# Token lists of both expert mixtures: digit tables by pairs of blocks, two operand buffers, 16 by 16 digits in the second mixture

**Profiler page.** One profiled execution on the slowest core, in us unless ns is written; L12 is line 12 of the kernel. 1 busy time (PEld: TensorE's weight loads), 2 busy tenths in 40 slices (PEclk: granted clock), 3 DMA queues, 4 the chain that ended last, 5 costly groups with the idle time before them and its releaser, 6 DMA issues. The chain is left out here.

```text
span 2375.2 us, 71605 instructions
## 1 busy us (share of the span) xinstructions
PE 1916.9 (81%) x29614; PEld 1287.6 (54%) x29614; DVE 1354.7 (57%) x2835; ACT 1177.2 (50%) x1640; POOL 1172.8 (49%) x1049
## 2 busy tenths in 40 slices
PE   5888889998669759999998238999989999956475
PEld 2555566666468545666665114555555555536354
DVE  3777765545377646666666136777754444427542
ACT  2777776666334314544445116666656666511121
POOL 4455544534125424888888526777763333202023
PEclk9999998868559958988889659999999999855556
DMA  5444444434231112333333353333344333342122
GB/s 162 137 150 140 144 146 123 135 103 141 64 70 29 43 45 66 67 67 67 65 68 55 30 129 98 122 118 123 123 119 115 117 118 117 91 119 73 24 47 32
DMA packets 224879, 225.62 MB, mean 95 GB/s; under 512 B 61712, under 2 KB 171072, under 8 KB 224576
## 3 DMA queue, kind: packets, MB, share of 16 engines
q1 hardware_dynamic: 199232, 201.62, 28.6%
q0 software_dynamic: 25344, 19.62, 6.3%
HBM read 143.13 MB, written 78.42 MB: 93 GB/s over the span
## 5 line engine op out<-in xcount | busy, mean ns | idle before, releaser
L477 DVE TENSOR_REDUCE A_row_max<-A_ps_ring 128x8 bf16<-128x1024 f32 (+1 forms) x512 | 516.6, 1009 | 320.3 <-PE A_ps_ring L563 317.1
L378 ACT ACTIVATE A_probs<-A_ps_ring 128x1024 f32<-128x1024 f32 (+1 forms) x512 | 524.8, 1025 | 314.5 <-PE A_ps_ring L642 311.2
L660 PE MATMUL A_ps_o<-A_probs,A_v_ones 128*32 128x128 f32 (+1 forms) x8192 | 356.8, 296 | 16.8 <-POOL A_probs L365 15.5
L1492 POOL DMA_INDIRECT M_experts_rows<-table,M_experts_index x144 | 167.9, 1166 | 180.5 <-DMA M_experts_index<-list 137.8
L1506 POOL DMA_INDIRECT acc<-M_experts_res,M_experts_index x128 | 222.3, 1737 | 67.4 <-issue 42.0
L660 PEld LDWEIGHTS A_ps_o<-A_probs,A_v_ones 128*32 128x32 f32 (+1 forms) x8192 | 206.1, 115 | 79.2 <-POOL A_probs L365 18.1
L1784 PE MATMUL M_experts_ps_l<-M_experts_valued,M_experts_hot_hi 128*64 128x128 f16 x768 | 182.1, 405 | 53.6 <-ACT M_experts_valued L1560 29.4
L578 PE MATMUL A_ps_ring<-A_q_parts,A_k_parts 32*128 32x128 f16 x4096 | 217.7, 227 | 0.0
L642 PE MATMUL A_ps_ring<-A_max_rows,sel 32*128 32x128 bf16 x4096 | 214.0, 225 | 0.0
L563 PE MATMUL A_ps_ring<-A_k_parts,A_q_parts 32*128 32x128 f16 (+1 forms) x4096 | 192.4, 214 | 23.0 <-ACT A_probs L378 19.3
L563 PEld LDWEIGHTS A_ps_ring<-A_k_parts,A_q_parts 32*128 32x128 f16 x4096 | 114.0, 96 | 154.5 <-issue 132.8
(11 more groups left out here) (229 smaller groups left out, 3993.0 us busy)
## 6 DMA issues: line engine op xcount, KB each, us to landing
A_q_parts<-parts_q SPq DMA_DIRECT2D x128, 256.0 KB, 3.2
parts_q<-A_q_both SPq DMA_DIRECT2D x64, 256.0 KB, 2.3
A_k_parts<-parts_k SPq DMA_DIRECT2D x64, 256.0 KB, 3.3
numerators<-A_raw SPq DMA_DIRECT2D x64, 256.0 KB
A_outT<-numerators SPq DMA_DIRECT2D x64, 256.0 KB, 3.2
A_outT<-reciprocals SPq DMA_DIRECT2D x64, 256.0 KB, 3.2
A_k_parts<-parts_k SPq DMA_DIRECT2D x64, 154.0 KB, 2.8
parts_k<-A_k_both SPq DMA_DIRECT2D x32, 256.0 KB, 3.4
```

Of the source, the lines that this page charges most:

```text
L378: nc.scalar.activation(probs[0:nk, n % 4, :], ring[0:nk, (2 * s) % 3].rearrange("p j n -> p (j n)"), ACT.Exp, scale=scale).then_inc(exp_do ...
L477: nc.vector.tensor_reduce(row_max[:, b % 2, 2 * half:2 * half + 2, 0:4], ring[:, (2 * s + 1) % 3, :, 0:4 * nk].rearrange("p j (g k) -> p j ...
L660: ins = mm(ps_o[32 * g:32 * g + VW, j * P:(j + 1) * P], v_ones[0:nk, q % 3, r, 4 * j + g, :], probs[0:nk, n % 4, (4 * jj + g) * P:(4 * jj ...
L1492: nc.gpsimd.indirect_dma_start(out=rows[:, q, t, :], out_offset=None, in_=table, in_offset=bass.IndirectOffsetOnAxis(ap=index[:, e, at:at ...
```

**Timings so far.**

- median of 3 runs: 2380.09 us (2375.18 to 2383.11)
- profiled execution: 2376.96 us, span 2375.2 us
- granted TensorE clock, mean: 0.835 of full speed
- busy over the span: PE 81%, DVE 57%, ACT 50%, POOL 49%
- first mixture, first list matmul to last scatter issued: 849.6 to about 1340 us
- second mixture, first digit to the end: 2217.3 to 2375.2 us

**Reference program.**

```python
# layer 0: 16 experts, each takes its C = 1024 best tokens
topk_weight, topk_idx = jax.lax.top_k(scores, C)
xg = flat_x[topk_idx]
h = jax.nn.gelu(xg @ Wg) * (xg @ Wu)          # per expert
flat_out = zeros.at[topk_idx.reshape(-1)].add(h @ Wd * topk_weight)
...
# layer 1: 8 experts, each token goes to 2, at most 80 tokens of a group per expert
pos = cumsum(mask_kt, axis=1) * mask_kt - 1.0   # slot of the token in the expert's list
expert_in = einsum('gtec,gth->egch', dispatch, x)
h = relu(einsum('egch,ehf->egcf', expert_in, wi))
y = einsum('gtec,egch->gth', combine, einsum('egcf,efh->egch', h, wo))
```

**Patch.** The tables `hot_hi`, `hot_lo` and `valued` had the block innermost (the digits of one block 64 fp16 values apart). Now blocks are taken in pairs (`C` = 32 pairs), with the digit next and the block of the pair innermost, so that the digits of one block are 2 fp16 values apart. `hot_hi` and `valued` have two buffers, by the pair of experts, and the waits on `list_made` go back one pair more. The constant `digit` is kept for 2 blocks and broadcast. In the second mixture, whose list has 256 slots, digits are 16 by 16 where they were 8 by 32 in a table padded to 32 by 32: its matmuls have 32 weight columns and 64 moving columns (64 and 128 before), and the clearing of `hot_hi` falls away. VectorE reads both lists of a pair in one instruction instead of two. The digits of the second pair are compared before the list of the first is read, and the cutting of the first expert's weights comes later on ScalarE and VectorE. The diff, cut only in unchanged lines:

```diff
     N = n_exp * HALVES
     NR = lead + 1
     n_rows = table.shape[0]
-    n_hi = n_t * P // 32
+    n_lo = 32 if n_t * P == 1024 else 16
+    n_hi = n_t * P // n_lo
+    C = B // 2
     n_pair = n_exp // 2
     first_pairs, built_at, listed_at, read_at = plan
...
         part = sb("part", [P, n_exp, B], I32)
         hi = sb("hi", [P, n_exp, B], F16)
         lo = sb("lo", [P, n_exp, B], F16)
-        hot_hi = sb("hot_hi", [P, 2, 32, B], F16)
-        hot_lo = sb("hot_lo", [P, 2, 32, B], F16)
-        valued = sb("valued", [P, 2, 2, 32, B], F16)
-        listed = sb("listed", [64, 2, 32])
-        empty = sb("empty", [64, 2, 32]) if fill else None
-        token = sb("token", [64, 2, 32], I32)
+        hot_hi = sb("hot_hi", [P, 2, C, 2, n_hi, 2], F16)
+        hot_lo = sb("hot_lo", [P, 2, C, n_lo, 2], F16)
+        valued = sb("valued", [P, 2, C, 2, 2, n_lo, 2], F16)
+        listed = sb("listed", [2 * n_hi, 2, n_lo])
+        empty = sb("empty", [2 * n_hi, 2, n_lo]) if fill else None
+        token = sb("token", [2 * n_hi, 2, 2, n_lo], I32)
         index = sb("index", [P, n_exp, n_t], I32)
         weight = sb("weight", [P, NR, nh])
         rows = sb("rows", [P, NR, nh, row])
...
         hid = sb("hid", [P, 2, n_col]) if gated else None
         hid_hi, hid_lo = (sb(f"hid_{x}", [P, 2, CK, n_col], F16) for x in ("hi", "lo"))
         res = sb("res", [P, NR, nh, D])
-        ps_l = a.ps(f"{name}_ps_l", [64, 512])
+        ps_l = a.ps(f"{name}_ps_l", [2 * n_hi, 512])
         ps_t = a.ps(f"{name}_ps_t", [P, 512])
         ps_g = a.ps(f"{name}_ps_g", [P, 2, 512])
         ps_u = a.ps(f"{name}_ps_u", [P, 2, 512]) if gated else None
         ps_d = a.ps(f"{name}_ps_d", [P, 2, 512])
         digits_done = sem("digits_done")
         hot_done, row_done, list_made = sem("hot_done"), sem("row_done"), sem("list_made")
-        cleared = sem("cleared")
         list_read, empty_done = sem("list_read"), sem("empty_done")
         token_done, token_stored = sem("token_done"), sem("token_stored")
         index_in = [sem(f"index_in{j}") for j in range(n_pair)]
...
             def _(sp):
                 def tokens(j):
-                    sp.wait_ge(token_done, 2 * j + 2)
+                    sp.wait_ge(token_done, j + 1)
                     for g in range(2):
-                        sp.dma_start(scratch[2 * j + g].rearrange("(h l) -> h l", l=32), token[32 * g:32 * g + n_hi, j % 2, :]
+                        sp.dma_start(scratch[2 * j + g].rearrange("(h l) -> h l", l=n_lo), token[n_hi * g:n_hi * g + n_hi, j % 2, g, :]
                                      ).then_inc(token_stored, 16)
                     sp.wait_ge(token_stored, 32 * (j + 1))
                     sp.dma_start(index[:, 2 * j:2 * j + 2, :], scratch[2 * j:2 * j + 2].rearrange("e (p t) -> p e t", t=n_t)
...
                 def rows_of(j):
                     for g in range(2):
                         act.wait_ge(hot_done, 4 * j + 2 * g + 1)
-                        if j >= 1:
-                            act.wait_ge(list_made, j)
-                        nc.scalar.activation(valued[:, g, 0], hot_lo[:, g], ACT.Copy, scale=w["row_no"][:, 0:1]).then_inc(row_done, 1)
+                        if j >= 2:
+                            act.wait_ge(list_made, j - 1)
+                        nc.scalar.activation(valued[:, j % 2, :, g, 0], hot_lo[:, g], ACT.Copy, scale=w["row_no"][:, 0:1]).then_inc(row_done, 1)
                 for j in range(first_pairs):
                     rows_of(j)
-                    if j == 0:
-                        cut_in(0)
+                cut_in(0)
                 cut_rows(0)
                 for m in range(N):
                     for ch in range(CK + 1):
...
                 def digits(es):
                     k = 4 * (es.start > 0)
-                    nc.vector.tensor_scalar(part[:, es], pos[:, es], 5, None, ALU.arith_shift_right).then_inc(digits_done, 1)
+                    nc.vector.tensor_scalar(part[:, es], pos[:, es], 5 if n_lo == 32 else 4, None, ALU.arith_shift_right).then_inc(digits_done, 1)
                     dve.wait_ge(digits_done, k + 1)
                     nc.vector.tensor_copy(hi[:, es], part[:, es]).then_inc(digits_done, 1)
                     dve.wait_ge(digits_done, k + 2)
-                    nc.vector.tensor_scalar(part[:, es], pos[:, es], 31, None, ALU.bitwise_and).then_inc(digits_done, 1)
+                    nc.vector.tensor_scalar(part[:, es], pos[:, es], n_lo - 1, None, ALU.bitwise_and).then_inc(digits_done, 1)
                     dve.wait_ge(digits_done, k + 3)
                     nc.vector.tensor_copy(lo[:, es], part[:, es]).then_inc(digits_done, 1)
...
                     e = 2 * j + g
                     if op == 0:
                         dve.wait_ge(digits_done, 4 if e == 0 else 8)
+                        if j >= 2:
+                            dve.wait_ge(list_made, j - 1)
+                    over = lambda t, n: t[:, e, :].rearrange("p (c n k) -> p c n k", n=1, k=2).to_broadcast([P, C, n, 2])
+                    table = lambda n: w["digit"][:, 0:1, 0:n, :].to_broadcast([P, C, n, 2])
+                    if op % 3 == 0:
                         if j >= 1:
-                            dve.wait_ge(list_made, j)
-                            dve.wait_ge(row_done, 2 * j)
-                    over = lambda t: t[:, e, :].rearrange("p (n b) -> p n b", n=1)
-                    if op % 3 == 0:
-                        nc.vector.tensor_tensor(hot_lo[:, g], over(lo).to_broadcast([P, 32, B]), w["digit"][:], ALU.is_equal
-                                                ).then_inc(hot_done, 1)
+                            dve.wait_ge(row_done, 2 * j + g - 1)
+                        nc.vector.tensor_tensor(hot_lo[:, g], over(lo, n_lo), table(n_lo), ALU.is_equal).then_inc(hot_done, 1)
                     if op % 3 == 1:
-                        nc.vector.tensor_tensor(hot_hi[:, g, 0:n_hi], over(hi).to_broadcast([P, n_hi, B]), w["digit"][:, 0:n_hi], ALU.is_equal)
+                        nc.vector.tensor_tensor(hot_hi[:, j % 2, :, g], over(hi, n_hi), table(n_hi), ALU.is_equal)
                     if op % 3 == 2:
                         dve.wait_ge(hot_done, 4 * j + 2 * g + 1)
-                        nc.vector.tensor_tensor(valued[:, g, 1], hot_lo[:, g], w["block"][:].rearrange("p (n b) -> p n b", n=1)
-                                                .to_broadcast([P, 32, B]), ALU.mult).then_inc(hot_done, 1)
+                        block = w["block"][:].rearrange("p (c n k) -> p c n k", n=1, k=2).to_broadcast([P, C, n_lo, 2])
+                        nc.vector.tensor_tensor(valued[:, j % 2, :, g, 1], hot_lo[:, g], block, ALU.mult).then_inc(hot_done, 1)
                 def read(j):
                     dve.wait_ge(list_made, j + 1)
+                    if j >= 1:
+                        dve.wait_ge(token_done, j)
                     if j >= 2:
                         dve.wait_ge(token_stored, 32 * (j - 1))
-                    for g in range(2):
-                        rows_g = slice(32 * g, 32 * g + n_hi)
-                        parts = ps_l[rows_g, 64 * g:64 * g + 64].rearrange("p (k l) -> p l k", k=2)
-                        to, whole, none = ((x[rows_g, j % 2, :] if x is not None else None) for x in (listed, token, empty))
-                        nc.vector.tensor_reduce(to, parts, AX.X, ALU.add).then_inc(list_read, 1)
-                        dve.wait_ge(list_read, 2 * j + g + 1)
-                        if fill:
-                            nc.vector.scalar_tensor_tensor(out=none, in0=to, scalar=0.0, in1=w["behind"][rows_g, :],
-                                                           op0=ALU.is_equal, op1=ALU.mult).then_inc(empty_done, 1)
-                            dve.wait_ge(empty_done, 2 * j + g + 1)
-                            nc.vector.scalar_tensor_tensor(out=whole, in0=to, scalar=-1.0, in1=none, op0=ALU.add, op1=ALU.add
-                                                           ).then_inc(token_done, 1)
-                        else:
-                            nc.vector.tensor_copy(whole, to).then_inc(token_done, 1)
+                    parts = ps_l[:, 0:4 * n_lo].rearrange("p (g k l) -> p g l k", g=2, k=2)
+                    whole = token[:, j % 2]
+                    nc.vector.tensor_reduce(listed[:], parts, AX.X, ALU.add).then_inc(list_read, 1)
+                    dve.wait_ge(list_read, j + 1)
+                    if fill:
+                        behind = w["behind"][:].rearrange("p (g l) -> p g l", g=1).to_broadcast([2 * n_hi, 2, n_lo])
+                        nc.vector.scalar_tensor_tensor(out=empty[:], in0=listed[:], scalar=0.0, in1=behind,
+                                                       op0=ALU.is_equal, op1=ALU.mult).then_inc(empty_done, 1)
+                        dve.wait_ge(empty_done, j + 1)
+                        nc.vector.scalar_tensor_tensor(out=whole, in0=listed[:], scalar=-1.0, in1=empty[:], op0=ALU.add, op1=ALU.add
```

(25 more changed lines are left out.)

**Forecast.** It took GpSimd's gathers and scatters to bound the first mixture and list matmuls to stand on the second's path. Second mixture, first mixture and constant: 2380 - 46 - 22 - 2 = 2310 us, range 2286 to 2340.

**Outcome.** Run time went down by 3.5%.

The changed kernel takes 2291.53 us (median of 4 runs, 2284.43 to 2299.07) where the kernel before takes 2377.64 (median of 4, 2374.57 to 2383.11): a ratio of 0.9645, 95% interval 0.9595 to 0.9695. The forecast was 2310 us, in a range of 2286 to 2340. The profiled execution took 2294.69 us with a span of 2292.9.

A forecast was written before the change was run, and what follows sets the result against it.

The forecast's parts named there:

- case without the layout: TensorE gains nothing from the shorter stride, only from fewer columns and the second buffer: about 2340 us.
- The price of a list matmul: List matmuls, second mixture: 0.23 us comes from values 128 bytes apart; 80 to 90 ns at 4 bytes and half the columns.
- The second mixture's sum: Second mixture: 24 us less from the first two lists and what surrounds them, 22 from the two later: 46 us.
- GpSimd bounds the first mixture: First mixture: GpSimd's some 450 us of gathers and scatters stay; earlier start and some 10 of 24.5 us waiting give 22.
- The second buffer: Second mixture: saves most of 7.3 us of table building between lists; first mixture: second list no longer waits for the first.
- The constant's smaller tables: Smaller tables of the constant give about 2 us.
- The digits: Second mixture: smaller tables and missing clear save about 4 us at first, later lists' tables 1 to 2 us each.
- The way to a slower kernel: VectorE comparisons at half speed disturb GpSimd over 1 us each, 48 times; matmuls gain nothing: near 2390 us; slower 0.03.

**Why the prediction was right, and where it was off.**

The main cause is the time that TensorE spends on the list matmuls, which went with the distance between the values that one matmul reads: 1.2 ns a column at 128 bytes, for each of 192 columns. With the pair layout alone put into the kernel before, it took 2295.8 us for 2370.6, 74.8 us less, where the whole change, beside the same kernel, gave 78.4. That does not make the layout nine tenths of the cause, as the parts of the change overlap. With the block put back innermost in the changed kernel, and its second buffer and 16 by 16 digits kept, it took 2315.0 us, still 60.3 under the kernel before beside it. By stages, against the kernel before:

| us saved | layout alone | all but the layout | whole change |
|---|---|---|---|
| first mixture | 31.3 | 13.7 | 30.5 |
| second mixture | 39.4 | 41.4 | 51.8 |

In the first mixture the layout carries the gain. In the second, either half gets three quarters of it or more, since both shorten the same lists: the first of them took 14.7 us before, 7.4 with 96 columns at the old distance, 5.4 with the layout and 192 columns, and 3.6 with both. The forecast had its case without the layout at about 2340 us; measured without it is 2315.0. So it put 40 us on the other parts, which by themselves gave 60, and 30 on the layout, which on top of them gave 24.

**The price of a list matmul.** The forecast took 0.23 us for 64 weight and 128 moving columns as the price of neighbours 128 bytes apart, and 80 to 90 ns with 4 bytes and half the columns. The mechanism was right. At 128 bytes 192 columns took 236 to 241 ns, at a granted clock of 0.50 in the second mixture as at 0.84 and more in the first, and 96 columns took 121 ns: 1.2 ns a column. With pairs, 192 columns took 64 to 68 ns at full clock, and 96 columns 61 ns while the clock was at half and 36 at full. The forecast price was too high, so the two later lists of the second mixture saved some 12 us each and not 9.6. The Trainium skill (SBUF — State Buffer, section "Door 1: The DMA port swizzle") says that accesses within a 16-byte line of SBUF run at full rate and that each one that crosses to another line pays; the trace agrees, with 1.2 ns a column at 128 bytes and the same 68 ns at 4 bytes as at 2.

**The second mixture's sum.** Up to TensorE's first matmul for the experts 24 us were forecast and 24.5 came (45.8 us behind the first digit before, 21.3 after). That is luck in part: the first two lists saved 22.4 us for the 18 forecast, and the second buffer, put down for most of 7.3, cost time (below). Behind that point 22 us were forecast and 27.3 came.

**The clock.** Left out of the forecast. In the second mixture's steps with list parts the granted clock was 0.50 before, although TensorE was busy for 21.4 of 25 us; with dense lists it rose to full at about 2221 us of the profile, for a time, and a matmul of 256 moving columns fell from 0.21 to 0.11 us. With the block put back innermost it was 0.50 in all eight list parts. Together with the shorter lists this makes the second mixture's gain 51.8 us where 46 were forecast; how much of it the clock gave was not separated.

**GpSimd bounds the first mixture.** Forecast, and right. From its second scatter to its last the mixture took 403.0 us before, 397.3 after and 399.2 with the slow lists put back: TensorE lost over 60 us of list work there (92.5 us in the steps before) and the time hardly moved. So 24.8 of the 30.5 us were gained ahead of the second scatter; the other 5.7 are near the spread of that stage, as the kernel that differs only in the second mixture's digits (8 by 32) took 401.5 us there and 477.0 in all. The terms were off in size: of the 24.5 us that GpSimd waited for early results the forecast let 10 go, and all went. The first wait, 11.4 us, stood behind the second list: TensorE took up the first rows 17.1 us behind the first gather, as that list of 14.7 us ended, and after the change 8.0 us behind it. The second, 13.0 us, stood behind the parts of the third list, four of 3.85 us before and of 1.09 after. That brings the gain to 30.5 us, or 27.6 in that other kernel, where 22 were forecast.

**The second buffer.** This step failed. The forecast let the second buffer save most of 7.3 us in the second mixture, and in the first it let the gathers start as much earlier as the first list is shorter. That list became 8.6 us shorter, and the first gather came only 3.7 us earlier. With the buffers and the order put back to one and the old one, the first gather came another 6.3 us and the second scatter of the first mixture 5.9 us earlier, and the second mixture was 3.9 us shorter; the layout alone, which also has one buffer and the old order, had its second scatter at the same 70.9 us. Once a list is short, the path to the first gather is list, read, store, index; the new order puts VectorE's tables for the next pair ahead of the read (the list was done at 856.2 us and read at 859.36), and the second list has room behind the index of the first in any case. In those stages the buffers with their order cost about 10 us; over the whole first mixture only 1.0 us of it was left (473.1 for 474.1), as the stage behind the second scatter was 5.0 us longer. Beside slow lists they do pay: with the block put back innermost and both kept, the second scatter came 10.0 us earlier than in the kernel before. Buffers and order were only taken back together, so which of them costs the time is argued from the order of the reads and not shown.

**The constant's smaller tables.** 2 us forecast. Building the constant took ScalarE 0.26 us for 1.91, once for each mixture; in the time nothing can be told, as the first mixture's first digit stood at 841.6 us before, 842.0 after and between 821 and 845 in all profiles.

**The digits.** The forecast gave the smaller tables and the missing clear some 7 us of the second mixture, beside their part in the list price. With 8 by 32 digits without padding the second mixture was 4.7 us longer. Between the layout alone (118.5 us) and the kernel with one buffer and 16 by 16 digits (102.2) lie 16.3 us, which are for dropping the padding, its clearing and the second read instruction, and for the new digits together. The list matmuls of that mixture are 8.7 us shorter in all, which leaves some 8 us for the rest, near the forecast; no part of that rest was tried alone.

**The way to a slower kernel.** It was comparisons at half speed on VectorE, which disturb GpSimd, and matmuls that gain nothing. The first half can be had: with the digit innermost VectorE's comparisons took 2.29 us and not 1.22, and the gathers averaged 1394 ns, where they took 1161 to 1299 in the other kernels. Even so the kernel took 2344.1 us (one run), under the kernel before, with list matmuls as quick as with pairs. So the pair serves both: two blocks innermost keep VectorE's rate, and digits 4 bytes apart are near enough for TensorE.

**What to carry to other kernels.**

Read the duration of a small matmul against its columns: when it is several times that of a dense one, and does not change with the granted clock, look at how far apart its operands' neighbours lie, and lay out the tables for the reader, with just enough left innermost for the writer. When a step on a path has become short, look again at the order around it: a second buffer that pays beside lists of 14.7 us had nothing left to hide at 6 us, and the work moved ahead of the read cost more than it hid. Put back one part of a change at a time and also try that part alone: where two parts shorten the same work, as here the layout and the halved columns, each looks like most of the gain by one trial and like a small share by the other. Where one engine's queue is always full, count what a change does ahead of its first long stretch, since load taken from the other engines behind that point gives nothing.

**What the runs showed of the hardware.**

A gather's instruction on GpSimd takes 1.01 us alone, 1.98 when it starts 0.13 us behind the start of a VectorE comparison of 1.22 us with both inputs in SBUF, and 2.99 under one of 2.28. It ends about 0.9 us behind the comparison, as if it began only then; so do all 18 gathers of the changed kernel's first mixture that start under an instruction on the digit tables (0.88 to 0.97 us). The Trainium skill (SBUF — State Buffer, section "🔬 SBUF: two separate sides") tells of a port pair that VectorE and GpSimd take from each other for whole instructions; the trace agrees, with these three durations. In the first mixture, which GpSimd bounds, 1.07 us more for each comparison went with 425.4 us from the second scatter to the last, where the other kernels took 397 to 404.

VectorE compares 2048 fp16 values in 1.22 us with two values or more innermost, and in 2.29 us when one input is constant along the innermost axis. The Trainium skill (VectorE: DVE Perf Modes, section "Mode 2×_1P — pack two bf16 into one 32-bit read") asks for neighbours one step apart for two results a cycle; the trace agrees, at 1.22 against 2.29 us.
